# Placing the row-maximum units of an attention loop in pairs in every other step

## The diff under test

Only the plan of where items stand in the 7 steps of a group changes: the first number of a pair is how many stand between the scores and prob times v, the second how many behind prob times v. The number of items (9 in a group: four units of group g+1, two of g+2, the turn of g+1, two more units of g+2) and their order stay. The order of VectorE's reads is derived from the same list.

```diff
@@ -225,7 +225,7 @@
-        ITEM_PLAN = ((0, 1), (0, 1), (1, 0), (1, 1), (0, 1), (0, 1), (1, 1))
+        ITEM_PLAN = ((2, 0), (0, 0), (2, 0), (0, 0), (2, 0), (1, 0), (1, 1))
         FOLD_AT = (1, 3)
```

## The program it belongs to

```python
def xattn(q, k, v, ...):                 # q = layernorm(x), k = v = ctx
    qh = split_heads(q @ wq + bq); kh = split_heads(k @ wk + bk); vh = split_heads(v @ wv + bv)
    scores = einsum('bhsk,bhtk->bhst', qh, kh) / sqrt(D_K)
    attn = softmax(scores, axis=-1)
    return merge_heads(einsum('bhst,bhtk->bhsk', attn, vh)) @ wo + bo

def ffn(x, ...):                         # x = layernorm(x)
    gates = entmax_bisect(xt @ Wr + br)  # 8 experts, alpha = 1.5
    h = relu(einsum('td,edf->etf', xt, W1) + b1[:, None, :])
    y = einsum('etf,efd->etd', h, W2) + b2[:, None, :]
    return einsum('etd,te->td', y, gates)

x = x + tanh(g_xattn[0]) * xattn(...)
x = x + tanh(g_ffn[0]) * ffn(...)
```

## Where the time went without the edit

| | |
|---|---|
| time, median of 3 executions | 212.99 us |
| profiled execution's own time | 212.56 us |
| its span, slowest core (all cores: 210.4 to 210.8) | 210.8 us |
| granted TensorE clock, all 40 slices | 9 of 9 |
| busy in the span: PE, DVE, ACT, POOL | 97%, 79%, 71%, 18% |
| the first and the last turn reach VectorE at | 32.8 us, 95.6 us |
| busy from 72 to 82 us: PE, DVE, ACT | 9.92, 9.16, 9.20 us of 10 |

### Its profile

One profiled execution on the slowest core, in us unless ns is written; L12 is line 12 of the kernel. 1 busy time (PEld: TensorE's weight loads), 2 busy tenths in 40 slices (PEclk: granted clock), 3 DMA queues, 4 the chain that ended last, 5 costly groups with the idle time before them and its releaser, 6 DMA issues.

```text
span 210.8 us, 4871 instructions; the slowest of 8 cores (210.4 to 210.8 us)
## 1 busy us (share of the span) xinstructions
PE 204.4 (97%) x1882; PEld 163.1 (77%) x1882; DVE 165.6 (79%) x329; ACT 149.2 (71%) x311; POOL 37.7 (18%) x57
## 2 busy tenths in 40 slices
PE   8999998999999999999999999999999999999993
PEld 8998876445554545544479999998999999999993
DVE  2596898889999899976854889887898788978552
ACT  2464425888889999898803978985888888888440
POOL 8127970000002350517001003100000000000000
PEclk9999999999999999999999999999999999999999
DMA  6973375739920006004100066655156655000001
GB/s 139 268 231 122 120 296 225 297 129 260 317 98 3 0 3 199 5 0 131 72 0 3 0 205 201 199 199 196 44 188 202 199 190 188 0 3 0 0 3 50
DMA packets 7079, 26.27 MB, mean 125 GB/s; under 512 B 1384, under 2 KB 3312, under 8 KB 5008
## 3 DMA queue, kind: packets, MB, share of 16 engines
q1 hardware_dynamic: 7056, 25.96, 37.8%
HBM read 19.98 MB, written 0.26 MB: 96 GB/s over the span
## 4 chain that ended last, share of the span: by engine, by line
PE 90%; ACT 5%; DVE 3%; issue 1%; DVEq 0%
PE psum L1274 22%; PE psum L1294 21%; PE psum L1197 13%; PE psum L1011 9%; PE psum L1073 7%; PE psum L1184 7%; PE psum L1004 5%; ACT prob L593 3%; DVE mx L721 1%; PE psum L1088 1%; ACT o_sb L583 1%; PE psum L1141 1%; PE psum L1103 1%; DVE divided L784 1%; PE psum L1324 1%
## 5 line engine op out<-in xcount | busy, mean ns | idle before, releaser
L721 DVE TENSOR_REDUCE mx<-psum 128x2 f32<-128x800 f32 (+2 forms) x64 | 61.5, 990 | 7.2 <-PE psum L1073 6.7
L593 ACT ACTIVATE prob<-psum 128x512 f32<-128x512 f32 (+1 forms) x112 | 57.3, 570 | 10.1 <-PE psum L1184 7.7
L838 DVE TENSOR_TENSOR w_lo<-w_raw,w_hi 128x512 fp32r<-128x512 f32 x56 | 38.5, 688 | 11.8 <-ACT w_hi L577 11.7
L577 ACT ACTIVATE w_hi<-w_raw 128x512 fp32r<-128x512 f32 x64 | 40.4, 631 | 0.0
L1294 PE MATMUL psum<-w_hi,h_hi 128*128 128x256 f32 x128 | 36.1, 282 | 0.0
L1294 PE MATMUL psum<-w_hi,h_lo 128*128 128x256 f32 x128 | 35.9, 281 | 0.0
L1294 PE MATMUL psum<-w_lo,h_hi 128*128 128x256 f32 x128 | 35.8, 280 | 0.0
L1197 PE MATMUL psum<-prob,v_sb 128*17 128x256 f32 (+1 forms) x416 | 35.1, 385 | 0.5
L1274 PE MATMUL psum<-xT_hi,w_hi 128*128 128x256 f32 x128 | 33.2, 281 | 0.0
L628 ACT ACTIVATE r_sb<-psum,cols_c 128x256 f32<-128x256 f32 x64 | 30.3, 473 | 4.2 <-PE psum L1274 3.0
L1274 PE MATMUL psum<-xT_hi,w_lo 128*128 128x256 f32 x128 | 32.9, 280 | 0.0
(11 more groups left out here) (166 smaller groups left out, 272.7 us busy)
## 6 DMA issues: line engine op xcount, KB each, us to landing
w_raw<-in_W SPq DMA_DIRECT2D x16, 1024.0 KB, 5.3
k_st<-kp_hi SPq DMA_DIRECT2D x14, 200.2 KB, 2.3
k_st<-kp_lo SPq DMA_DIRECT2D x7, 200.2 KB, 2.3
ctx_raw<-in_ctxT SPq DMA_DIRECT2D x2, 400.0 KB, 7.9
q_st<-qp_hi SPq DMA_DIRECT2D x4, 128.0 KB, 2.2
ctx_raw<-in_ctxT SPq DMA_DIRECT2D x1, 402.0 KB, 6.1
ctx_raw<-in_ctxT SPq DMA_DIRECT2D x1, 399.0 KB, 9.3
k_st<-kp_hi SPq DMA_DIRECT2D x6, 50.0 KB, 1.9
```

Source lines behind the costliest of these rows:

```text
L577: eng.activation(dst, raw, ACT.Copy).then_inc(S_("we_hi"), 1)
L593: eng.activation(prob[gs % PR][0:r, 0:len(tiles), h, :], score_bank(gs, h)[0:r, 0:S * len(tiles)] .rearrange("p (n s) -> p n s", s=S), ACT ...
L721: eng.tensor_reduce(mx2[:, g % 2, st, :, c], slot_of(item).rearrange("p (h t) -> p h t", h=HG)[:, :, 0:real_width(c)], AX.X, ALU.max).then ...
L838: eng.tensor_tensor(dst, raw, hi.bitcast(fp32), ALU.subtract).then_inc(S_("we_lo"), 1)
```

## Timing with the edit

Change in run time: +4.0%.

The kernel after takes 221.5 us (221.48 and 221.57 in its undisturbed executions) against 212.99 us before: ratio 1.0403, 95% interval 1.0372 to 1.0433. The profiled execution took 221.48 us and its cores span 219.0 to 219.7 us. On a program with eight cores some executions have cores at a lower granted clock; they are left out here, and where a run had hardly any other, its cores at full clock are compared by their spans.

A forecast was written before the change was run, and what follows sets the result against it. TensorE, VectorE and ScalarE were taken as nearly full in the attention loop, ScalarE with least room. A net 0.9 us a group over seven seams, about 6.3 us, gave 219.3 us, range 214.5 to 222.5.

The forecast's parts named there:

- the wait would be at the seam of two groups: Step 0 of each group: TensorE stands 0.5 to 0.8 us for unit 5 until VectorE has read unit 3.
- the scores of step 1 would end 1.1 us later: From the start of step 0's scores to the end of step 1's: 1.45 us before, ending 1.1 us later after.
- it would reach the end: Attention loop: ScalarE, with least room once it prepares expert weights, idles about 1.1 us and cannot fill the gap.
- part of it would come back: Steps 1 and 2: step 1 has no unit left, step 2's pair fills TensorE's output-copy wait; net 0.9 us a group.
- the later pairs would cost little: Pairs after step 0's: they have free slots and should cost little; no separate size given.
- The strongest way to the other side: Units after scores hide weight loads, VectorE starts earlier; group at 8.97 us or slightly below, 212.5 us; within 2% given 0.26.

## Looking back

### Why the prediction was right, and what it sized too small

The main cause of the 8.5 us (212.99 to 221.5 us) is the pair of units in step 0 of each group. (A unit is a tile of scores that TensorE makes only so that VectorE can take row maxima from it; prob times v is the product of the exponentials with v.) There are two PSUM slots, the two units before the pair (units 2 and 3) have just been written in the step before, and the pair's second unit may be written only when VectorE has read the later of them. TensorE stands for that read, with prob times v and the next scores behind it. ScalarE, which has almost no slack in the loop, idles until the scores of step 1 come: 1.20 us in six of the seven groups that hold a pair, and 0.88 in the first. Three runs show it. That pair alone, put into the kernel before, costs 3.0% (220.3 to 220.6 us, a group of 9.96 us in place of 8.87). Moving only its second unit behind prob times v in the changed kernel takes the group from 10.18 to 9.43 us. Shortening VectorE's reads of units 2 and 3 to a quarter takes a group of the changed kernel from 10.18 to 9.55 us and its time from 221.5 to 217.5 us (218.7 in a second execution), and leaves the kernel before where it was (ratio 1.0000, 0.9989 to 1.0011).

The whole loss can be placed by the starts of ScalarE's exponentials. The table has the us from the first exponential of one step to the first of the next, means of four middle groups on core 0. The steps left out of it stay as they are to 0.01 us (steps 1 to 2: 1.24; 5 to 6: 1.49) or 0.03 us (3 to 4: 1.23, and 1.20 in the fifth row).

| kernel | 0 to 1 | 2 to 3 | 4 to 5 | 6 to the next 0 | group |
|---|---|---|---|---|---|
| before | 1.19 | 1.48 | 1.20 | 1.06 | 8.88 |
| the changed kernel | 2.29 | 1.48 | 1.35 | 1.10 | 10.18 |
| before, with the pair of step 0 alone | 2.28 | 1.48 | 1.19 | 1.06 | 9.96 |
| changed, second unit of step 0 behind prob times v | 1.54 | 1.48 | 1.35 | 1.10 | 9.43 |
| changed, steps 0 and 1 as before | 1.19 | 2.20 | 1.35 | 1.10 | 9.78 |
| changed, short reads of units 2 and 3 | 1.67 | 1.47 | 1.35 | 1.10 | 9.55 |
| before, with one pair in step 4, slots free | 1.20 | 1.48 | 1.35 | 1.06 | 9.04 |

Between two turns, from which the other group times of this document are taken, the last column comes out the same to 0.01 us.

So of the 1.3 us that a middle group lost, 1.10 are the pair of step 0, 0.15 the pair of step 4, 0.04 go with the turn that now stands ahead of prob times v (they are there in the four kernels with that turn and in no other), and the pair of step 2 costs nothing.

Point by point:

- That the wait would be at the seam of two groups, for the slot of unit 3: right. The chain of waits goes through the two reads of VectorE (1.94 us) and then to unit 5. TensorE idled 0.49 us for it and its weight load 0.75, where 0.5 to 0.8 had been forecast.
- That the scores of step 1 would end 1.1 us later against those of step 0: right, mechanism and size. ScalarE starts on them 2.29 us behind step 0's, in place of 1.20, and idles 1.20 us for them, in place of 0.10.
- That it would reach the end because ScalarE is nearly full: right. ScalarE's idle time before the exponentials rose by 8.7 us, and the span by 8.9.
- That part of it would come back, because step 1 has no unit left and the pair of step 2 fills TensorE's wait for the output copy, 0.2 us net: wrong. This is the term of the sum that was mis-sized. Nothing came back, and 0.2 us were added (0.15 at step 4 and 0.04 at the end of the group). In steps 1, 2 and 3 ScalarE sets the pace: it has no gap before the exponentials of steps 2 and 3 in either kernel, and takes 1.24 and 1.48 us to get from step 1 to 2 and from 2 to 3 in both. TensorE's time saved in the empty steps 1 and 3 lies beside that. A middle group lost 1.31 us, not 0.9, and the time rose by 8.5 us, not 6.3. By ScalarE's first exponentials on core 0 the seven groups that hold pairs lost 8.45 us together, the first only 0.96 and the last 1.13.
- That the later pairs would cost little: right, 0.15 us a group. With its slots free a pair still makes ScalarE idle 0.27 us, since units, prob times v and the next scores (0.36 + 0.56 + 0.43 = 1.35 us) outlast the two exponentials (1.09). One such pair alone, put into step 4 of the kernel before, cost 0.16 us a group and 0.5% of the time. The pair of step 2 shows no such gap, since ScalarE also prepares expert weights there and needs 1.48 us to the next step.
- The strongest way to the other side, that units between scores and prob times v would hide their weight loads: it did not happen. A unit behind the scores adds 0.18 us to the chain and a unit behind prob times v 0.38, but the scores then take 0.43 us behind prob times v and 0.25 behind a unit. The sums are 0.61 and 0.63 us: what the unit saves, the scores pay.

How much of the 1.10 us is the wait for the slot, and how much the pair as such? With free slots the pair of step 4 fed ScalarE after 1.35 us. If the pair of step 0 did so too, it would cost 1.35 - 1.19 = 0.16 us, and some 0.94 us are the wait. That is an estimate from these rows. The short reads took away 0.62 us of it, and could not take all: unit 5 still started right behind the short read of unit 3.

The Trainium skill's page "TensorEngine Tiling (Array Packing)", section "Key Properties", says that a change of tiling mode drains TensorE. The rows agree with it as far as they go: scores and units use 64 rows each, prob times v has 17 columns on 128 rows, and whichever of the first two comes right behind prob times v costs some 0.2 us more. They don't separate a drain from weights that could not be loaded ahead.

The Trainium skill's page "PSUM — Partial Sum Buffer", section "Engine vs sequencer instructions", says that matmuls start and complete in program order. The trace agrees: at the seam unit 5 starts at 66.99 us, and prob times v, whose inputs were made two steps before, starts at 67.37, behind it.

In the changed kernel with steps 0 and 1 as before, the loss is again mostly one wait. A unit then stands at the end of step 1, right ahead of the pair of step 2, and the slot wait moves to that pair: 2.20 us from step 2 to 3 in place of 1.48. So a pair is dear where the item ahead of it has not been read yet. In the changed kernel the empty steps 1 and 3 give VectorE the time to read it.

### What to carry to other kernels

With two alternating buffers, placing two items together asks for both at once. Look at when the item just ahead of them was written, and what stands behind the second in the producer's program order. Grouping work of one engine pays back nothing in the steps left empty when another engine sets the pace there; compare each step's sum, not the average, with what the pacing engine needs in that step (here 1.35 us of TensorE cost 0.15 us where ScalarE needed 1.20 to the next step, and nothing where it needed 1.48). An engine that is nearly full can still have work that costs nothing. VectorE was busy for 9.16 of 10 us in the loop of the kernel before, and cutting two of its eight reads in a group to a quarter gave nothing there; in the changed kernel, where a pair waited for those reads, it gave 4 us. And when a variant is made to clear one position, see that the hazard has not moved to the next one.

### What the runs showed of the hardware that I had not expected

Where no unit waits for its slot, a unit (two matmuls in 64-row tiles) adds 0.18 us to the chain behind others of that shape and 0.38 us behind the 17-column matmuls of prob times v, and the four matmuls of the scores about 0.25 and 0.43 us. In the chains read, the place of the change of shape moved this 0.2 us from one to the other and did not remove it. A unit that starts right behind the read that frees its slot takes the long time too: 0.45 us behind another unit, and 0.36 behind scores.
